# Later loads dealt over the sequences, first pieces from two queues, value products of the first eight heads one place later

### What does this kernel compute?

```python
xs = x[:, :, :EMBED_DIM]                      # (8, 256, 128)
q = jnp.einsum('bte,hde->bhtd', xs, wq)       # k, v alike
wei = jnp.einsum('bhtd,bhsd->bhts', q, k) * scale
wei = jnp.where(causal, wei, -jnp.inf)
wei = jax.nn.softmax(wei, axis=-1)
out = jnp.einsum('bhts,bhsd->bhtd', wei, v)   # to (8, 256, 128), padded to 256
x = _layernorm(x + out)
```

### What was edited?

Of the later loads and the loads of x, only x of sequence 4 is still issued ahead of the loop. The others are dealt over its turns, behind the transfers that the turn needs. `write_pieces(2)` now stands ahead of all of them. The bias of the experts gets a semaphore of its own, and GpSimd splits it at step 4 instead of 2. For sequence 0 ScalarE issues the transfers of k, and SyncE those of q. For the others k is read ahead of q, and the first chunk of `scores_a` waits for k and even q alone, the second for odd q. The value products of heads 0 to 7 move one place later: even heads from place 10 to 11, odd heads from 11 to place 0 of the next step, and `o_out`, which copies both from PSUM, goes with them.

```diff
@@ semaphores
-        qk_rows = [sem(f"qk_rows{i}") for i in range(2)]
+        qk_rows = [[sem(f"{name}_rows{i}") for i in range(2)] for name in ("k_and_even_q", "odd_q")]
...
-        ld_later, masks = sem("ld_later"), sem("masks")
+        ld_later, ld_e0b, masks = sem("ld_later"), sem("ld_e0b"), sem("masks")
@@ helpers for both queues
+        def spread_run(eng, b, a, j):
+
+            (lo, hi), row = RUNS[a][j], sum(h - l for l, h in RUNS[a][:j])
+            eng.dma_start(pieces_d[b % 2, a, row:row + hi - lo].rearrange("i c d (r t) -> (c d r) i t", t=T),
+                          piece[:, b % 2, lo:hi, a, :]).then_inc(spread, 16)
+
+        def rows_of(eng, b, a, par):
+
+            rows = slice(64 * par, 64 * par + SPREAD[a] * HD)
+            dst = qT[rows, b % KB, par, :, :] if a == 0 else kT[rows, b % KB, :, :]
+            eng.dma_start(dst, pieces_d[b % 2, a, 0:SPREAD[a], par]).then_inc(qk_rows[1 if a == 0 and par == 1 else 0][b % 2], 16)
@@ sync
             def write_pieces(b):
-                at_least(sp, qk_rows[b % 2], 64 * (b // 2))
+                for par in range(2):
+                    at_least(sp, qk_rows[par][b % 2], (48, 16)[par] * (b // 2))
                 for ready, runs in ((part_hi, (2, 1)), (part_mid, (0, 2)), (part_low, (1, 0))):
                     sp.wait_ge(ready, b + 1)
-                    for a in range(2):
-                        spread_run(b, a, runs[a])
+                    for a in range(2 if b > 0 else 1):
+                        spread_run(sp, b, a, runs[a])
...
-                for a in range(2):
+                for a in (1, 0) if b > 0 else (0,):
                     for par in range(2):
-                        rows = slice(64 * par, 64 * par + SPREAD[a] * HD)
-                        dst = qT[rows, b % KB, par, :, :] if a == 0 else kT[rows, b % KB, :, :]
-                        sp.dma_start(dst, pieces_d[b % 2, a, 0:SPREAD[a], par]).then_inc(qk_rows[b % 2], 16)
+                        rows_of(sp, b, a, par)
...
             read_rows(1)
-            for b in range(4, NB):
-                load_x(b)
+            load_x(4)
+            write_pieces(2)
...
-            for dst, src in later:
-                sp.dma_start(dst, src, allow_slow_non_contiguous=True).then_inc(ld_later, 16)
-            write_pieces(2)
+            turns = ((1,), (0,), (2, 3), (4, 5, 6, 7, 8), (9,), (10,), (11,), ())
             for b in range(NB):
 
                 sp.wait_ge(nmT_sb, b + 1)
...
                 if b + 3 < NB:
                     write_pieces(b + 3)
-            sp.wait_ge(ld_later, 16 * N_LATER)
+                if b + 5 < NB:
+                    load_x(b + 5)
+                for i in turns[b]:
+                    sp.dma_start(*later[i], allow_slow_non_contiguous=True).then_inc(ld_e0b if i == 1 else ld_later, 16)
+            sp.wait_ge(ld_later, 16 * (N_LATER - 1))
@@ gpsimd
-                pool.wait_ge(ld_later, 16 * N_LATER)
+                pool.wait_ge(ld_e0b, 16)
...
-                if s == 2:
+                if s == 4:
                     bias_parts()
@@ scalar
+            def first_runs():
+                act.wait_ge(part_mid, 1)
+                spread_run(act, 0, 1, 2)
+                act.wait_ge(part_low, 1)
+                spread_run(act, 0, 1, 0)
+
+            def first_rows():
+                act.wait_ge(spread, 96)
+                act.wait_ge(k_ones, 2)
+                for par in range(2):
+                    rows_of(act, 0, 1, par)
...
                     if k == HI_SLOT and has(QK):
                         high(s + 2)
+                        if s == -2:
+                            act.wait_ge(part_hi, 1)
+                            spread_run(act, 0, 1, 1)
+                        if s == -1:
+                            first_rows()
...
                         inT_out(s + 3)
+                        if s == -2:
+                            first_runs()
...
-                    if k == 11 and has(NMT):
-                        o_out(s - 1, 0)
+                    if k == 0 and has(OT0):
+                        o_out(s - 2, 0)
...
             nmT_out(LATE + 2)
+            o_out(LATE + 1, 0)
@@ tensor
-                if k == 0:
-                    pe.wait_ge(qk_rows[b % 2], 64 * (b // 2 + 1))
+                if k < 2:
+                    pe.wait_ge(qk_rows[k][b % 2], (48, 16)[k] * (b // 2 + 1))
...
-                    if k in (10, 11) and has(NMT):
-                        values(s - 1, 0, k - 10)
+                    if k == 11 and has(NMT):
+                        values(s - 1, 0, 0)
+                    if k == 0 and has(OT0):
+                        values(s - 2, 0, 1)
 
             nm_rows_T(LATE + 2)
+            values(LATE + 1, 0, 1)
```

### What does the profiler show before the change?

The page is one execution under the profiler, slowest core; times in us unless marked ns, Lnnn a source line. Parts: engine busy times, 40 slices in busy tenths (PEclk is TensorE's granted clock), DMA queues, the critical chain, the costliest instruction groups (busy, mean ns, idle before and its releaser), DMA issues.

```text
span 447.1 us, 7807 instructions
## 1 busy us (share of the span) xinstructions
PE 367.8 (82%) x2682; PEld 290.2 (65%) x2697; DVE 294.3 (66%) x837; ACT 200.0 (45%) x434; POOL 200.0 (45%) x305
## 2 busy tenths in 40 slices
PE   5564089899988879766579898999999999999991
PEld 2343056667666555444358776988888888988881
DVE  4156067878886662488899788478548886476543
ACT  2101056667656557466425634244525336333331
POOL 8710042523434333457623325445345666545652
PEclk9879589999999898998979998899999999999997
DMA  4559954244132000000000021112013114112401
GB/s 113 166 151 238 315 150 121 61 122 144 49 111 79 4 3 1 2 0 3 0 1 1 1 51 69 48 24 73 23 48 95 62 36 104 38 36 85 115 4 48
DMA packets 30262, 31.26 MB, mean 70 GB/s; under 512 B 3568, under 2 KB 23408, under 8 KB 30224
## 3 DMA queue, kind: packets, MB, share of 16 engines
q1 hardware_dynamic: 29304, 30.53, 23.7%
q10 hardware_dynamic: 920, 0.25, 0.3%
HBM read 21.99 MB, written 8.59 MB: 68 GB/s over the span
## 4 chain that ended last, share of the span: by engine, by line
PE 41%; DVE 10%; POOL 2%; issue 2%; ACT 1%; ACTq 0%; POOLq 0%; DVEq 0%
PE mm L1673 25%; PE dn L1673 11%; DVE above L1382 3%; PE tr L1673 2%; DVE bst L1436 1%; PE tr L1708 1%; DVE x L1456 1%; DVE thr L1393 1%; POOL act_lo L1237 1%; PE mm L1637 1%; POOL rstd L1208 1%; PE tr L1699 1%; PE tr L1649 1%; DVE met L1390 1%; PE tr L1666 0%
## 5 line engine op out<-in xcount | busy, mean ns | idle before, releaser
L589 DVE TENSOR_REDUCE mx<-abank 128x2 f32<-128x512 f32 (+1 forms) x96 | 64.6, 685 | 48.8 <-PE abank L733 48.4
L387 POOL TENSOR_SCALAR_AFFINE_SELECT probs<-probs 128x1024 f32<-128x1024 f32 x32 | 35.0, 1094 | 87.7 <-ACT probs L473 87.7
L473 ACT ACTIVATE probs<-bbank 128x512 f32<-128x512 f32 x96 | 55.2, 603 | 40.3 <-PE bbank L747 38.3
L1237 POOL TENSOR_TENSOR act_lo<-act_in,act_hi 128x256 fp32r<-128x256 f32 x72 | 53.1, 759 | 26.9 <-ACT act_hi L1348 26.2
L1673 PE MATMUL mm<-hT_hi,w_hi 128*128 128x512 f32 x144 | 58.8, 408 | 0.3 <-DVE half L1580 0.3
L1673 PE MATMUL mm<-hT_lo,w_hi 128*128 128x512 f32 x144 | 57.1, 396 | 0.0
L1673 PE MATMUL mm<-hT_hi,w_lo 128*128 128x512 f32 x144 | 57.0, 396 | 0.0
L747 PE MATMUL bbank<-qT,kT 128*128 128x128 bf16 (+1 forms) x256 | 37.7, 255 | 21.4 <-DMA qT<-nmT 21.3
L1243 POOL TENSOR_TENSOR act_in<-half,uw 128x256 f32<-128x256 f32 x32 | 31.0, 970 | 52.2 <-DVE uw L1596 52.2
L1580 DVE SCALAR_TENSOR_TENSOR half<-half,mm 128x512 f32<-128x512 f32 x36 | 24.7, 685 | 36.6 <-ACT half L1353 36.4
L1348 ACT CAST act_hi<-act_in 128x256 fp32r<-128x256 f32 x72 | 27.6, 405 | 40.8 <-DVE act_in L1599 33.4
(11 more groups left out here) (247 smaller groups left out, 827.1 us busy)
## 6 DMA issues: line engine op xcount, KB each, us to landing
wb<-shares SPq DMA_DIRECT2D x32, 256.0 KB, 3.4
qT<-pieces SPq DMA_DIRECT2D x16, 224.0 KB
pieces<-piece SPq DMA_DIRECT2D x16, 192.0 KB, 4.9
kT<-pieces SPq DMA_DIRECT2D x16, 192.0 KB
x<-in_L_attn_x SPq DMA_DIRECT2D x8, 256.0 KB, 7.2
pieces<-piece SPq DMA_DIRECT2D x16, 128.0 KB, 4.1
out<-x SPq DMA_DIRECT2D x8, 256.0 KB, 2.9
pieces<-piece SPq DMA_DIRECT2D x16, 64.0 KB, 2.8
```

The lines of the kernel that those rows point to most:

```text
L387: pool.affine_select(out=part, in_=part, compare_op=ALU.is_ge, fill=0.0, base=0, pattern=[[0, 8], [1, P]], channel_multiplier=-1).then_inc ...
L473: act.activation(probs[:, u, k % 6, :], bbank[n % 3][:, :], ACT.Exp, scale=SCALE).then_inc(b_exp, 1)
L589: dve.tensor_reduce(mx[:, t, par, pairs[0]:pairs[-1] + 1], abank[n % 2][:, :].rearrange("p (h s) -> p h s", h=len(pairs)), AX.X, ALU.max). ...
L1237: pool.tensor_tensor(act_lo[:, j % 2, at].bitcast(F32R), act_in[:, j % 2, at], act_hi[:, j % 2, at], ALU.subtract).then_inc(lo_ok, 1)
```

### What were the times without the change?

| | before |
|---|---|
| median of 3 runs | 450.31 us (448.28 to 451.79) |
| the profiled execution | 449.12 us, span 447.1 us |
| TensorE matmul busy | 367.8 us, 82% of the span |
| VectorE busy | 294.3 us, 66% |
| ScalarE, GpSimd busy | 200.0 us each, 45% |
| DMA | 31.26 MB |
| matmul busy from 22 to 36 us | 9.34 us of 14.00, granted clock 0.76 |
| matmul busy from 36 to 50 us | 3.44 us of 14.00, DMA share 0.96 |
| matmul busy from 50 to 67 us | 9.04 us of 17.00, granted clock 0.73 |
| matmul busy from 84 to 100 us | 14.52 us of 16.00, DMA share 0.35 |

### Did it help?

New time over old: 0.9597, so faster.

| | before | after |
|---|---|---|
| median | 451.05 us (4 runs) | 432.32 us (428.68 to 434.57, 4 runs) |
| ratio | | 0.9597 (0.9502 to 0.9692) |
| profiled execution: time, span | 449.12 us, 447.1 us | 432.58 us, 430.6 us |
| first scores_a, start | 24.02 us | 24.19 us |
| first scores_b, start | 56.57 us | 40.58 us |

One of the four runs before, 455.43 us, was a slow one and is left out of the ratio.

The account below looks back on a forecast made before the run. TensorE was taken to set the attention's pace, busy nine tenths of a steady step, except for one hole. The terms -15 - 1 - 1.5 - 1 - 1.5 + 2 sum to -18 us, giving 432.3 us, between 429 and 438.

Parts of the forecast that it names:

- The hole: First step computing scores for exponentials: TensorE's 15.88 us idle for sequence 0's maxima should close whole, leaving the landing; 15 us.
- The clock behind the hole: Matmuls after the hole run at the lower clock at first, four in 0.61 us against 0.40 later; 1 us back.
- The first scores: They waited 5.75 us for k, issued behind q; from a second queue k should come about 1.5 us sooner.
- The wait before sequence 1: TensorE's wait of 1.58 us there, beside the crowd of loads, should mostly go; 1 us.
- The later value products: In the attention they meet finished masks; 1.5 us of the 4.6 us cost, since VectorE then waits less too.
- The dealt loads beside rows and maxima: Dealt loads share the queue with rows and maxima in every step, where late landings stop TensorE; costs 2 us.

### Why was the prediction right, and which of its steps missed?

The prediction was 432.3 us between 429 and 438, and 432.32 us was measured. **The main cause is the one it named.** TensorE stood idle for 15.88 us in the first step with second scores, because SyncE issues in program order, and the small transfer with half of the maxima of sequence 0 stood behind twelve later loads and the pieces of sequence 2. ScalarE sent the other half at 38.96 us, SyncE sent its own at 52.29 us. With the loads dealt over the steps it goes out at 38.27 us, and the wait is 0.57 us. The landing became shorter too, from 4.28 us between SyncE's issue and use (52.29 to 56.57) to 2.31. With this part of the change alone (it brought the bias's own semaphore and its later split with it) the kernel took 430.41 us, ratio 0.9549 (0.9476 to 0.9622), so it carries all of the gain that shows in whole runs: the full change has 0.9597 (0.9502 to 0.9692).

**That dealing matters, and not only what comes first, is shown from two sides.** With all twelve loads in one burst behind the first turn, the first hole closed and one of 14.67 us opened a step later: 447.74 us, ratio 0.9967. With the loads left where they were and the first maxima sent from ScalarE's queue, TensorE started the second scores at 44.30 us but then stood for 14.05 us before sequence 2, whose rows were behind the same loads: 452.56 us, ratio 1.0078.

Term by term, in the profiled executions:

- The hole, forecast at -15 us: -15.33. Right.
- The clock behind the hole, forecast at -1: with the value products in their old place, the stretch from the first second scores to the next maxima went from 11.62 to 11.03 us, so -0.6. Right in kind. The granted clock from 36 us to the next maxima was 0.79 before and 1.00 after, and TensorE's idle stretch ahead of the lower level is gone. The Trainium skill (TensorE: Matmul & The Clock Gate, Part 1: The HAM clock gate) says that the throttled state is the default and activity releases it; by that rule, too, a closed hole gives time back, and the trace agrees.
- The first scores, forecast at -1.5 because k would be issued from a second queue: +0.17. **This step failed.** Issue was not what set the landing: k went out 2.13 us sooner (14.31 instead of 16.44 us), and the first scores began no sooner. In the changed kernel with one queue for the first sequence the scores began at 24.26 us, with two at 24.19. With two queues and nothing issued behind the rows until they had landed, the scores began at 24.07 us, and the DMA share from 16 to 22 us was 0.42, worth 6.7 of 16 engines. So these reads alone keep only part of the engines busy, and neither the issuer nor other traffic sets their landing. Why they do so is not shown by a run. The Trainium skill (DMA: Bandwidth & Descriptors, Why a DMA increments its semaphore by 16 and not by 1) says that a transfer runs on the largest number of engines up to 16 that divides the slowest dimension of both sides, and, when SyncE or ScalarE issues it, on the lowest-numbered ones. By that rule q (56 partitions from 7 slots) would use 7 engines and k (48 from 6) would use 6 of the same; this is an estimate from the page, a share of at most 7/16 = 0.44, and the measured 0.42 agrees. No run here changed the shape.
- The wait before sequence 1, put down to the crowd of loads and forecast at -1: the 1.58 us are gone, and the stretch from the first scores to the transposed maxima became 0.83 us shorter. The size is right, the cause only in part: with the loads alone dealt the wait was still 0.91 us, and it is gone in the three kernels that read k ahead of q as well (with the full change, with its value products put back, and with its first transfers from one queue).
- The later value products, forecast at -1.5: seven steps took 109.39 and 109.56 us with them in the old place and 108.29 and 108.67 us in the new, so -0.7 to -1.3. Right in kind, a little too large. The wait for masks went (1.4 us between 80 and 135 us), but that for the maxima's transfer grew from 1.9 to 3.1 us there. In the median nothing is seen of it: 432.14 us with the products put back.
- The dealt loads beside rows and maxima, forecast at +2: the five steady steps took 80.50 us before and 80.56 after. **This term was mis-sized.** The loads alone moved cost 0.2 us in one step. The DMA share over these steps rose from 0.32 to 0.49, while TensorE's waits for the maxima's transfer were 2.6 us in all before and 2.3 us with the loads alone dealt.
- Not in the sum at all: the layers behind the attention took 254.98 us before and 258.37 after, with the same code. Over the eight traces they took 251.84 us (granted clock 0.97) to 258.49 us (0.93). The attention alone became 19.89 us shorter, 1.9 more than the whole forecast of -18. The last steps of the attention show the reverse, 17.06 to 15.12 us with the granted clock at 0.90 before and 1.00 after. Some of that is the value products' (15.50 to 15.12 us at full clock), the rest the clock's.

So the closeness to 0.1 us is luck. The large term was read well. A start that did not improve (1.7 us missed) and loads that cost nothing (2 us missed the other way) cancel, and single runs of the changed kernel differ by more than either (428.68 us at a granted clock of 0.970, 434.57 us at 0.947).

### What carries over to other kernels?

When an engine waits for a small transfer, look at what its queue issues ahead of it, and deal bulk loads into the slack of each step. Here, moving them as a block, or sending the one small transfer another way, only handed the hole to the next transfer of that queue. Before a transfer is split between two issuing engines, look at the DMA share while it runs alone: if it is far below one and issue takes a small part of the landing, as here, a second issuer may bring nothing, and the shape of the transfer is worth a test.

### What did the runs show of the hardware that was not expected?

- Issue of a transfer can take several times longer behind many others. The last load of 1024 KB took SyncE 3.30 us to issue in the crowd of the kernel before, 3.57 us in the burst and 0.73 us when dealt, and the six transfers of pieces behind the burst took 8.83 us where they take 2.94 us a step later. The number of loads ahead is not all of it: the load of the 2 KB bias took 3.05 us in the kernel before, 1.04 us dealt and 0.60 us in the burst, and in the first and the last of these it was the fourth of the twelve.
- The 832 KB of rows of one sequence (two transfers of 224 KB and two of 192) needed 9.7 us from issue to use with the queues to themselves (14.34 to 24.07 us), at 130 GB/s between 16 and 22 us, while mixed traffic reached 261 GB/s between 44 and 67 us in the burst kernel.
- TensorE's granted clock dips to its lower level at places that differ from kernel to kernel, in dense stretches too: it is 0.83 from 352.23 to 372.23 us in the changed kernel with TensorE busy for 20.00 of 20.00 us. The same layers took 251.84 us at a clock of 0.97 and 258.49 us at 0.93, 6.65 us more, with TensorE busy for 221.98 and 229.25 us.
